# Edge attention loops: which engine multiplies the vectors by the edge's direction

### What does this kernel compute?

```python
ms = src_s[edge_src] + dst_s[edge_dst]
mv = src_v[edge_src] + dst_v[edge_dst]
w1, w2, w3, w4, w5 = jnp.split(w, [C0, 2 * C0, 2 * C0 + C1, 2 * C0 + 2 * C1], axis=1)
o0a = w1 * ms
o0b = w4 * (jnp.einsum('eud,ed->eu', mv, Y1) / SQ3)
o1a = (w2 * ms)[:, :, None] * Y1[:, None, :]
o1b = w3[:, :, None] * mv
o1c = w5[:, :, None] * (jnp.cross(mv, Y1[:, None, :]) / SQ2)
ds = jnp.concatenate([o0a, o0b], axis=1)
dv = jnp.concatenate([o1a, o1b, o1c], axis=1)
ls, lv = _eq_lin(ds, dv, lin_ws, lin_bs, lin_wv)
```

### Which lines change?

In both loops ScalarE now multiplies the 32 vectors, as gathered, by each component of the direction: six activations of 128x96 a group, with the component as a per-partition scale, before it evacuates the turned product. VectorE forms the cross product's differences and the dot product's sums from these, and multiplies by the weights afterwards, on a third of the width. In layer 0 it first multiplies the message by `y0`, and ScalarE does six such activations more for the second product. All other stages but the gathers run one iteration later (lag plus one).

```diff
@@ -1146,10 +1134,14 @@
-        prod = k.sb("prod", [128, 2, PW])
-        t1 = k.sb("dot_terms", [128, 2, 3, CV])
-        t2 = k.sb("cross_terms", [128, 2, 3, FV])
+        by_y = [k.sb(f"vectors_by_y{n}", [128, 2, 3, FV]) for n in range(2)]
+        val_y = k.sb("values_by_y", [128, 2, 3, FV]) if first else None
+        by_y0 = k.sb("message_by_y0", [128, 2, FN]) if first else None
+        raw_b = k.sb("scalars_for_vectors", [128, 2, CS])
+        crossed = k.sb("crossed", [128, 2, FV])
+        dotted = k.sb("dotted", [128, 2, CV])
+        dotted2 = k.sb("dotted_values", [128, 2, CV]) if first else None
...
-                for stage, lag in ((gather, 0), (add_target, 1), (split, 3)):
+                for stage, lag in ((gather, 0), (add_target, 1), (split, 4)):
...
             if first:
-                order = ((turn_second, 4), (front, 1), (maxima, 4), (turn_first, 2), (values, 4),
-                         (edge_weights, 1), (dense, 2), (fetch, 4), (turn_logits, 3), (total, 5))
+                order = ((turn_second, 5), (front, 2), (maxima, 5), (turn_first, 3), (values, 5),
+                         (edge_weights, 2), (dense, 3), (fetch, 5), (turn_logits, 4), (total, 6))
             else:
-                order = ((front, 1), (turn_first, 2), (maxima, 4), (more_maxima, 4),
-                         (edge_weights, 1), (dense, 2), (fetch, 4), (turn_logits, 3), (total, 5))
+                order = ((front, 2), (turn_first, 3), (maxima, 5), (more_maxima, 5),
+                         (edge_weights, 2), (dense, 3), (fetch, 5), (turn_logits, 4), (total, 6))
...
+            def by_component(out, vectors, y, s, counter, size=CV):
+
+                for u in range(2):
+                    for i in range(3):
+                        last = act.activation(out(u, i), vectors(u), ACT.Copy, scale=rows[s][:, u, y + i:y + i + 1])
+                last.then_inc(counter, 1)
+
+            R_V = R_Y + 1 if first else R_U3
+
+            def vectors(at):
+                g, s, r = at
+                act.wait_ge(whole[s], r * 32 + 32)
+                if past(g, 2):
+                    act.wait_ge(tensored, (g - 1) * S1)
+                by_component(lambda u, i: by_y[g % 2][:, u, i, :], lambda u: msg[s][:, u, CS:FN], R_V, s, turned_by_y)
+
+            def values_by_y(at):
+                g, s, r = at
+                act.wait_ge(logited, g * S2 + 2)
+                by_component(lambda u, i: val_y[:, u, i, :], lambda u: vv[:, u, :], R_V, s, values_turned)
+
             if first:
-                order = ((exps, 5), (evac_second, 4), (exp_correction, 5), (evac_first, 2),
-                         (front, 1), (rows_of_logits, 3), (squash, 2))
+                order = ((exps, 6), (evac_second, 5), (exp_correction, 6), (vectors, 2), (evac_first, 3),
+                         (front, 2), (values_by_y, 4), (rows_of_logits, 4), (squash, 3))
             else:
-                order = ((exps, 5), (exp_correction, 5), (evac_first, 2), (front, 1),
-                         (rows_of_logits, 3), (squash, 2))
+                order = ((exps, 6), (exp_correction, 6), (vectors, 2), (evac_first, 3), (front, 2),
...
-            def product(a, b, cvec, dvec, xvec, y0, y, m, sem, base):
-
-
-                at = [base]
-
-                def add(ins):
-                    ins.then_inc(sem, 1)
-                    at[0] = at[0] + 1
-
-                vec = m[:, :, 128:512].rearrange("p u (i q) -> p u i q", i=3)
-                y4 = y.unsqueeze(3)
-                if y0 is not None:
-                    add(dve.tensor_tensor(m[:, :, 0:64], a, y0.to_broadcast([128, 2, 64]), ALU.mult))
-                    add(dve.tensor_tensor(vec[:, :, :, 64:96], cvec,
-                                          y0.unsqueeze(3).to_broadcast([128, 2, 3, CV]), ALU.mult))
-                add(dve.tensor_tensor(t1[:], dvec, y4.to_broadcast([128, 2, 3, CV]), ALU.mult))
-                dot_at = at[0]
-                add(dve.tensor_tensor(t2[:], xvec.unsqueeze(2).to_broadcast([128, 2, 3, FV]),
-                                      y4.to_broadcast([128, 2, 3, FV]), ALU.mult))
-                cross_at = at[0]
-                add(dve.tensor_tensor(vec[:, :, :, 0:64], b.unsqueeze(2).to_broadcast([128, 2, 3, 64]),
-                                      y4.to_broadcast([128, 2, 3, 64]), ALU.mult))
-                dve.wait_ge(sem, dot_at)
-                add(dve.tensor_tensor(t1[:, :, 0, :], t1[:, :, 0, :], t1[:, :, 1, :], ALU.add))
-                sum_at = at[0]
-                dve.wait_ge(sem, cross_at)
+            def cross(of, out, add):
+
                 for i in range(3):
                     q, z = (i + 1) % 3, (i + 2) % 3
-                    add(dve.tensor_tensor(vec[:, :, i, 96:128], t2[:, :, z, CV * q:CV * q + CV],
-                                          t2[:, :, q, CV * z:CV * z + CV], ALU.subtract))
-                    if i == 0:
-                        dve.wait_ge(sem, sum_at)
-                        add(dve.tensor_tensor(m[:, :, 64:96], t1[:, :, 0, :], t1[:, :, 2, :], ALU.add))
-
-            def factors(s):
-                rw = rows[s]
-                if first:
-                    return rw[:, :, R_Y:R_Y + 1], rw[:, :, R_Y + 1:R_Y + 4]
-                return None, rw[:, :, R_U3:R_U3 + 3]
+                    add(dve.tensor_tensor(out(i), of[:, :, z, CV * q:CV * q + CV],
+                                          of[:, :, q, CV * z:CV * z + CV], ALU.subtract))
 
             def tensor(at):
 
                 g, s, r = at
-                base = g * S1
+                n = [g * S1]
+
+                def add(ins):
+                    ins.then_inc(tensored, 1)
+                    n[0] += 1
+
+                m, v = ten[0], by_y[g % 2]
+                vec = m[:, :, 128:512].rearrange("p u (i q) -> p u i q", i=3)
+                ws = p_w[:, :, 0:128].rearrange("p u (t n) -> p u t n", t=2)
+                wv = p_w[:, :, 128:WN].rearrange("p u (t n) -> p u t n", t=3)
+                y0, y = rows[s][:, :, R_Y:R_Y + 1], rows[s][:, :, R_Y + 1:R_Y + 4]
+                sc, fv = msg[s][:, :, 0:CS], msg[s][:, :, CS:FN]
                 dve.wait_ge(whole[s], r * 32 + 32)
                 dve.wait_ge(weighed, g + 1)
                 if past(g, 1):
                     dve.wait_ge(turned1, g)
-                pr, m = prod, ten[0]
-                wa = p_w[:, :, 0:128].rearrange("p u (t n) -> p u t n", t=2)
-                wv = p_w[:, :, 128:WN].rearrange("p u (t n) -> p u t n", t=3)
-                sc = msg[s][:, :, 0:CS]
-                fv = msg[s][:, :, CS:FN].rearrange("p u (i n) -> p u i n", i=3)
                 if first:
-                    dve.tensor_tensor(ab_view(pr), wa, sc.unsqueeze(2).to_broadcast([128, 2, 2, CS]),
-                                      ALU.mult).then_inc(tensored, 1)
-                    for u in range(2):
-                        dve.tensor_tensor(
-                            cdx_view(pr, u), wv[:, u].unsqueeze(2).to_broadcast([128, 3, 3, CV]),
-                            fv[:, u].unsqueeze(1).to_broadcast([128, 3, 3, CV]), ALU.mult)\
-                            .then_inc(tensored, 1)
-                    n = 3
+                    add(dve.tensor_tensor(by_y0[:], msg[s][:], y0.to_broadcast([128, 2, FN]), ALU.mult))
+                    add(dve.tensor_tensor(raw_b[:], ws[:, :, 1, :], sc, ALU.mult))
+                    dve.wait_ge(tensored, g * S1 + 1)
+                    sc, fv = by_y0[:, :, 0:CS], by_y0[:, :, CS:FN]
+                    add(dve.tensor_tensor(m[:, :, 0:64], ws[:, :, 0, :], sc, ALU.mult))
                 else:
-
-                    dve.tensor_tensor(m[:, :, 0:64], wa[:, :, 0, :], sc, ALU.mult).then_inc(tensored, 1)
-                    dve.tensor_tensor(pr[:, :, P_B:P_B + 64], wa[:, :, 1, :], sc, ALU.mult)\
-                        .then_inc(tensored, 1)
-                    vec = m[:, :, 128:512].rearrange("p u (i q) -> p u i q", i=3)
-                    for t, out in ((0, vec[:, :, :, 64:96]),
-                                   (1, pr[:, :, P_D:P_D + FV].rearrange("p u (i n) -> p u i n", i=3))):
-                        dve.tensor_tensor(out, wv[:, :, t:t + 1, :].to_broadcast([128, 2, 3, CV]), fv,
-                                          ALU.mult).then_inc(tensored, 1)
-                    dve.tensor_tensor(pr[:, :, P_X:P_X + FV].rearrange("p u (i n) -> p u i n", i=3),
-                                      wv[:, :, 2:3, :].to_broadcast([128, 2, 3, CV]), fv,
-                                      ALU.mult).then_inc(tensored, 1)
-                    n = 5
-                dve.wait_ge(tensored, base + n)
-                y0, y = factors(s)
-                vec3 = lambda lo: pr[:, :, lo:lo + FV].rearrange("p u (i n) -> p u i n", i=3)
-                product(pr[:, :, P_A:P_A + 64], pr[:, :, P_B:P_B + 64], vec3(P_C), vec3(P_D),
-                        pr[:, :, P_X:P_X + FV], y0, y, m, tensored, base + n)
```

(82 more changed lines are left out.)

### What does the profiler show before the change?

The page is one execution under the profiler, slowest core; times in us unless marked ns, Lnnn a source line. Parts: engine busy times, 40 slices in busy tenths (PEclk is TensorE's granted clock), DMA queues, the critical chain, the costliest instruction groups (busy, mean ns, idle before and its releaser), DMA issues. The chain is left out here.

```text
span 9072.8 us, 155495 instructions
## 1 busy us (share of the span) xinstructions
PE 7137.0 (79%) x41668; PEld 6060.5 (67%) x41668; DVE 6597.4 (73%) x25901; ACT 3523.9 (39%) x10585; POOL 5692.5 (63%) x6658
## 2 busy tenths in 40 slices
PE   0304888888888888999989998688777777777776
PEld 0203777777777776777767777578766666666665
DVE  4404888888899995555566665466689999999983
ACT  0001333333333333555556665488722222222222
POOL 6877888888865552777647775244466666666650
PEclk9999999999999996999989998555588888888885
DMA  5332223222222221222212222122222222222220
GB/s 209 79 63 51 51 51 52 52 51 51 52 43 38 37 36 26 55 55 55 51 41 60 60 60 42 34 49 49 50 50 48 48 49 49 49 49 49 48 38 9
DMA packets 685117, 473.77 MB, mean 52 GB/s; under 512 B 312707, under 2 KB 641592, under 8 KB 684003
## 3 DMA queue, kind: packets, MB, share of 16 engines
q0 software_dynamic: 256000, 249.17, 15.5%
q1 hardware_dynamic: 418178, 188.98, 8.9%
q10 hardware_dynamic: 10078, 25.68, 0.8%
HBM read 364.19 MB, written 97.24 MB: 51 GB/s over the span
## 5 line engine op out<-in xcount | busy, mean ns | idle before, releaser
L1277 POOL DMA_INDIRECT l_edges_message<-target_table,l_edges_rows x880 | 1519.1, 1726 | 267.9 <-issue 267.6
L817 PE MATMUL l_edges_sums<-l_edges_prod,l_edges_hot 128*125 128x192 f32 (+1 forms) x7040 | 1172.9, 320 | 8.0 <-DVE l_edges_prod L876 7.8
L1267 POOL DMA_INDIRECT l_edges_message<-message_table,l_edges_rows x880 | 883.4, 1004 | 348.1 <-issue 329.8
L817 PEld LDWEIGHTS l_edges_sums<-l_edges_prod,l_edges_hot 128*125 128x125 f32 x7040 | 1088.0, 188 | 10.2 <-issue 9.6
L1524 ACT ACTIVATE l_edges_logits_turned<-l_edges_head_logits 12x256 bf16<-12x256 f32 (+1 forms) x440 | 164.2, 373 | 2368.0 <-PE l_edges_head_logits L1379 2368.0
L730 POOL DMA_INDIRECT l_edges_message<-message_table,l_edges_rows x880 | 870.3, 989 | 253.3 <-issue 214.7
L779 ACT ACTIVATE l_edges_hot<-l_edges_hot,l_edges_rows 128x125 f32<-128x125 f32 x3080 | 936.7, 390 | 4.9 <-POOL l_edges_hot L742 4.9
L1342 PE MATMUL l_edges_turned<-k_consts,l_edges_tensor_product 128*128 128x128 f32 x5280 | 729.9, 284 | 249.7 <-ACT l_edges_tensor_turned L1494 182.5
L1366 PE MATMUL l_edges_dense<-l_edges_dense_v,l_edges_tensor_turned 128*128 128x128 f32 x5280 | 909.7, 318 | 0.0
L1366 PEld LDWEIGHTS l_edges_dense<-l_edges_dense_v,l_edges_tensor_turned 128*128 128x128 f32 x5280 | 827.7, 227 | 64.8 <-issue 61.7
L1342 PEld LDWEIGHTS l_edges_turned<-k_consts,l_edges_tensor_product 128*128 128x128 f32 x5280 | 614.2, 145 | 305.4 <-issue 229.6
(11 more groups left out here) (369 smaller groups left out, 18112.4 us busy)
## 6 DMA issues: line engine op xcount, KB each, us to landing
l_edges_rows<-rows_by_dst SPq DMA_DIRECT2D x660, 90.0 KB, 2.2
l_edges_message<-message_table,l_edges_rows POOLq DMA_INDIRECT x1760, 2.6
rows_by_dst<-front_pad_d SPq DMA_DIRECT2D x20, 990.0 KB, 17.8
l_radial_rows<-rows_by_dst SPq DMA_DIRECT2D x220, 90.0 KB
place_row_buffer<-in_edge_rows_dram SPq DMA_DIRECT2D x50, 328.1 KB
rows_by_src<-front_pad_s ACTq DMA_DIRECT2D x20, 759.0 KB, 12.5
l_edges_rows<-rows_by_src SPq DMA_DIRECT2D x220, 69.0 KB
l_edges_message<-target_table,l_edges_rows POOLq DMA_INDIRECT x880, 3.7
```

The costliest lines, as they stand in the source:

```text
L817: last = pe.matmul(out[0:PB, bank, col:col + n], hot[b][:, u, y, :], m, start=u == 0, stop=u == 1, skip_group_check=True)
L1267: pool.indirect_dma_start(out=msg[s][:, u, :], out_offset=None, in_=k.table, in_offset=bass.IndirectOffsetOnAxis(ap=rows[s][:, u, R_SRC:R_ ...
L1277: pool.indirect_dma_start(out=msg[s][:, u, :], out_offset=None, in_=k.table_dst, in_offset=bass.IndirectOffsetOnAxis(ap=rows[s][:, u, R_DS ...
```

### How fast was the old version?

| stretch (us from the start) | what runs | PE | DVE | ACT | POOL | granted clock |
|---|---|---|---|---|---|---|
| 1000 to 2400 | layer 0's loop, with placing (115 groups) | 1188 | 1252 | 478 | 1152 | 0.92 |
| 2700 to 3250 | layer 0's loop, placing done (47.5 groups) | 478 | 510 | 195 | 300 | 0.94 |
| 7000 to 8600 | layer 3's loop (156 groups) | 1257 | 1456 | 433 | 1006 | 0.83 |

### What was expected?

GpSimd was taken to bound layer 0's first 150 groups, with VectorE nearly full elsewhere. 9070 - 110 (layer 3) - 28 (layer 0's last 70 groups) + 10 (fill and drain) gave about 8940; predicted 8945 us, between 8850 and 9065.

### Did it help?

New time over old: 0.9849, so faster.

The changed kernel takes 8934.72 us (median of four runs, 8927.33 to 8939.69) against 9071.14 for the kernel before: a ratio of 0.9849, 95% interval 0.9832 to 0.9866, or 136 us less. The forecast of 8945 us is close, but its parts are not: layer 3, which was to give most, gave nothing, and layer 0's placing groups, which were to give nothing, gave about half.

What follows compares the result with a forecast made beforehand.

Steps and rivals of the forecast that it cites:

- layer 0's placing groups gain nothing, since GpSimd sets their pace: Layer 0's first 150 groups: GpSimd's indirect DMAs run back to back, so VectorE's saving buys 0 us.
- layer 3 keeps 0.5 us of VectorE's 1.1: Layer 3: VectorE sheds about 1.1 us of 10.26 a group, stalls return part; 0.5 us kept over 220 groups, 110 us.
- let TensorE cost 0.1 us: Layer 3: TensorE, whose weights matmul now waits for ScalarE's front copies, takes another 0.1 us of the saving.
- layer 0's last 70 groups keep 0.4 us each: Layer 0's last 70 groups: 0.4 us a group kept of VectorE's saving, 28 us in all.
- The ring of twelve multiplies, the second product and the next tensor product: Layer 0's last 70 groups: ScalarE's multiplies and VectorE's two products close a ring of about 11.1 us.
- one more iteration costs 10 us: Both loops: one more iteration to fill and drain them costs about 10 us.
- The way to a slower time: Layer 3: late evacuation and front copies hold TensorE 0.4 us a group more, about 9160 us; slower had chance 0.14.

### Why the forecast total held and two of its parts did not

The main cause of the 136 us: the lags, by which the gathers run one iteration further ahead, make 56 us (with them alone the kernel took 9015.01 us, 9070.57 before), all in layer 0's placing groups, where GpSimd's instructions got shorter; the work moved from VectorE to ScalarE makes the other 80 us (9015.01 to 8934.72), nearly all in layer 0's last 70 groups (74 us in the traces), where VectorE had been busy 510 of 550 us; layer 3 makes none of it.

*Step: layer 0's placing groups gain nothing, since GpSimd sets their pace. Wrong, by 69 us.* GpSimd does set it: it idles 2.16 us a group in the kernel before and 2.16 with the lags alone, nearly all of it for its own issue (in the kernel before, 10 of the 81.3 us ahead of the placed rows were waits for VectorE). What failed is the step from there to 0 us: it took GpSimd's durations as fixed. They fell when the lags changed, with VectorE's work untouched: the four instructions that split the logits went from 1.82 to 1.41 us a group, and a group from 12.12 to 11.67 us. The moved work added nothing to that (11.66 us).

How long such an instruction takes depends on which VectorE instruction it meets. Of the 115 runs of the split's first subtraction in the kernel before, between 1000 and 2400 us, 21 started in VectorE's product of 576 elements with both operands in SBUF (tiles made with `k.sb`; TensorE's results lie in PSUM) and took 0.61 us; 10 started in one of 384 elements and took 0.41; 53 started in the additions and subtractions of 64 elements and took 0.21; the rest took 0.20 to 0.41. With the lags alone 87 of 120 started in products that read the weights from PSUM and took 0.20. VectorE's load isn't what lengthens it: in the last groups of the same loop, where VectorE is busier (510 of 550 us, against 1252 of 1400 while rows are placed), all 47 runs took 0.20, each started in a product that reads the values from PSUM. The Trainium skill, on the page "SBUF — State Buffer", section "SBUF: two separate sides", says that a VectorE instruction with two SBUF inputs and a GpSimd instruction that reads SBUF take a shared port pair in turn, each for its whole length. These rows agree with it.

The amount of such VectorE work alone didn't decide: two spare VectorE products a group, with two SBUF operands, slowed the placing groups from 11.66 to 11.99 us, and two spare reductions of the same elements, with one, slowed them to 11.93. A target gather that started under a spare product took 1.86 us, under a spare reduction 1.58, and otherwise 1.66. The reductions cost most of their time elsewhere: one of GpSimd's split instructions grew from 277 to 459 ns, though none of its 117 runs met a reduction; the 50 that started in a product of 384 elements with two SBUF operands took 0.78 us. The same page of the Trainium skill says in its section "Who interferes with whom" that a reduction never contends with GpSimd. The gathers that met one agree with it.

So the reductions acted for the most part by shifting the products. That GpSimd's durations follow the alignment is shown; why the new lags align the loops better stays open. The kernel before had VectorE's first product waiting for a target gather in 67 of 115 placing groups (43.9 us in all), and with the lags alone that wait was gone.

*Step: layer 3 keeps 0.5 us of VectorE's 1.1. Wrong, by the whole 110 us.* The mechanism was named, but a term of its ring was too small. VectorE did shed the work: 1456 us busy in 1600 became 1301. But a group stayed at 10.24 us, because ScalarE's six multiplies (1.69 us, forecast 1.6) closed a ring that goes around once an iteration. One of them took 359 ns. The Trainium skill, "ScalarE: Activation LUTs", section "What ACT_TABLE_LOAD costs", has 186 ns, 93 more for an operand per partition and 0.833 an element; an estimate from that is 359 ns for 96 elements, and the trace agrees. The ring: weights matmul, dense matmuls and turned logits on TensorE, 4.96 us on average; the turned logits' copy on ScalarE and the softmax argument, which starts 5.64 us after the weights matmul; then 1.3 us to ScalarE's first multiply, 1.6 to the evacuation, 0.9 to the front copies, and 0.8 to the next weights matmul, which follows their end. That makes up the 10.24 us. The forecast had let TensorE cost 0.1 us; in the trace its wait for the evacuation grew from 0.8 to 2.1 us a group. TensorE's clock is a smaller part of it: the granted clock in this stretch was 0.83 before and after, a mix of the two levels, 1.2 and 2.4 GHz, in an iteration in which TensorE waits for maxima and evacuations. Six dense matmuls took 0.83 us at the fast level and 1.49 at the slow one, and about half of them were slow (52% before, 57% after). But even the 24 iterations in which all twelve were fast took 10.11 us: there VectorE does not wait for the turned logits but 0.6 us for logits matmuls that wait for the same evacuation. The 24 with all twelve slow took 11.19, the other 108 took 10.06.

Moving the multiplies behind the front copies, with nothing else changed, took the kernel from 8934.72 to 8855.63 us and a layer-3 group to 9.90 us: their place in ScalarE's order held layer 3 at 10.24. It gave 0.34 us, not 1.1, since a second ring is behind the first: from the weights matmul by the turned logits, VectorE's argument, logits and fourth maximum to the next weights matmul. TensorE still waits 1.1 us a group for that maximum and VectorE 0.9 for the logits. Here TensorE's clock goes with the time: iterations with all twelve dense matmuls fast took 9.23 us on average, with all slow 10.71. What a fast clock throughout would give, no run shows.

*Step: layer 0's last 70 groups keep 0.4 us each. Right in kind, too small: 1.05 us, 74 us in all.* The ring of twelve multiplies, the second product and the next tensor product was forecast at 11.1 us; the group takes 10.52, and one link of the ring shows: VectorE waits 0.66 us a group for ScalarE's second six. Two spare products of 0.75 us each, put in front of that wait, ended it and lengthened the group to 11.10 us, by less than their own time. That link of the ring among the waits of the changed kernel, 2700 to 3250 us (total us, times, longest):

```profile
DVE l_edges_dotted_values L1721 <- ACT l_edges_values_by_y L1536: 34.4, 52, 0.8
```

TensorE, which waits less in the shorter iteration, has a granted clock of 1.00 there, 0.94 before.

*Step: one more iteration costs 10 us.* The first softmax argument of layer 0 came 6.5 us later than before; layer 3's own start cost nothing that shows.

So 110 us that did not come were made up by 69 and 46 that were not expected. The total was near by cancellation, which is luck. *The way to a slower time*, that the late evacuation holds TensorE's next iteration more than VectorE gains, is the mechanism that was at work in layer 3; it took the gain and no more. That the group came out at 10.24 us, as before, is a coincidence as far as the runs show: before, VectorE was busy 1456 of 1600 us, and after it the ring through the multiplies held the pace.

### What carries over to other kernels?

When work moves to an engine that has time to spare, write out every ring that passes through the place where it goes, with each engine's measured durations at the clock it really runs at: here the busy share of ScalarE (433 of 1600 us) said nothing, and its order was worth 0.34 us a group. Put work that is not urgent where the engine waits anyway; here that place, behind the front copies and ahead of a wait of 5 us a group for turned logits, was free. And when a change moves a pipeline's lags as well, time the lags alone: here they were 56 of 136 us. And look at single iterations before calling a mean a ring's length: here 9.90 us was a mix of iterations from 9.1 to 11.1.

### What did the runs show of the hardware that was not expected?

GpSimd's first subtraction of 128x8 elements took 327 ns on average in the kernel before and 205 with only the lags changed, at the same VectorE work a group. A run of it took 0.61 us when it started in a VectorE product of 576 elements with both operands in SBUF, 0.41 in one of 384, and 0.20 in one that reads PSUM. The loop that GpSimd paces changed by 3.7%, from 12.12 to 11.67 us a group, with no work changed.
